# Graph attention on one core: products of two steps summed in one VectorE instruction, with a ring of four steps of K rows

## What was changed

VectorE sums the products of two consecutive steps with one instruction of 128 x 2048 elements in and 128 x 32 out, after every second multiply from step 2 on, and once more at the end of a half. Four product buffers are kept instead of two, and the ring of K rows holds four steps instead of eight, so a gather for step n waits for the multiply of step n-4 instead of n-8. The number of turns in the gather loop stays two.

```diff
-RING, V_RING = HALF, BODY
-PRODS = 2
+RING, V_RING = HALF // 2, BODY
+PRODS = 4
@@ gather_rows
-    turns = 2 * ring // HALF
+    turns = max(2, 2 * ring // HALF)
@@ score, vector
                 def add_up(n, step, s):
                     dve.wait_ge(multiplied, step)
                     nc.vector.tensor_reduce(
-                        k.edge[:, bass.ds(n * TPS, TPS), :],
-                        prod[:, s % PRODS].rearrange("p t (h d) -> p t h d", d=D), AX.X, ALU.add
-                    ).then_inc(dve_summed, 1)
+                        k.edge[:, bass.ds(n * TPS, 2 * TPS), :],
+                        prod[:, s % PRODS:s % PRODS + 2].rearrange("p r t (h d) -> p (r t) h d", d=D), AX.X, ALU.add
+                    ).then_inc(dve_summed, 2)
...
-                            multiply(step, s, half + 1)
+                            multiply(step, s, 2 * half + (s // RING + 1))
...
-                            if s > 0:
-                                add_up(n + s - 1, before, s - 1)
+                            if s > 0 and s % 2 == 0:
+                                add_up(n + (s - 2), before, s - 2)
...
-                        add_up(n + HALF - 1, step, HALF - 1)
+                        add_up(n + (HALF - 2), step, HALF - 2)
```

## The program it belongs to

```python
N, E, H, D, C, L = (2500, 40000, 8, 64, 512, 2)
for l in range(L):
    q = (x @ Wq[l] + bq[l]).reshape(N, H, D)
    k = (x @ Wk[l] + bk[l]).reshape(N, H, D)
    v = (x @ Wv[l] + bv[l]).reshape(N, H, D)
    a = (q[dst] * k[src]).sum(-1) * scale
    amax = jax.ops.segment_max(a, dst, num_segments=N)
    e = jnp.exp(a - amax[dst])
    denom = jax.ops.segment_sum(e, dst, num_segments=N)
    alpha = e / (denom[dst] + 1e-16)
    agg = jax.ops.segment_sum(alpha[:, :, None] * v[src], dst, num_segments=N).reshape(N, C)
    x = agg + (x @ Ws[l] + bs[l]) + enc
x = layer_norm(x, ln_g, ln_b)
x = jax.nn.relu(x @ W1 + b1) @ W2 + b2 + x
```

## Baseline

| | |
|---|---|
| time, median of 3 runs | 2242.29 us (2241.26 to 2244.35) |
| the profiled execution | 2240.99 us, span 2239.2 us |
| VectorE (DVE) busy | 2009.6 us, 90% |
| TensorE (PE) busy | 1878.1 us, 84% |
| GpSimd (POOL) busy | 1505.0 us, 67% |
| K gathers (L657, all_work) | 704, 668.9 us busy, 226.5 us idle before them |
| multiplies (L879) | 352, mean 1220 ns, 35.4 us idle before them |
| sums (L884) | 352, mean 1208 ns, no idle before them |

### Its profile

How to read it: one execution, slowest core, us unless ns; L and a number is a source line. 1 busy time by engine, 2 the same in 40 slices (tenths; PEclk the granted TensorE clock), 3 DMA queues, 4 the chain that set the end, 5 groups by cost and what they waited for, 6 DMA issues and landing times. The chain is left out here.

```text
span 2239.2 us, 30463 instructions
## 1 busy us (share of the span) xinstructions
PE 1878.1 (84%) x7660; PEld 1415.6 (63%) x7661; DVE 2009.6 (90%) x2398; ACT 539.9 (24%) x1070; POOL 1505.0 (67%) x1499
## 2 busy tenths in 40 slices
PE   7699998985489999996999889954998878769997
PEld 6566666663367777774666666633676555557776
DVE  7499999999899999993999999988999888878994
ACT  3133333332311111112333333332111000032222
POOL 2177777775677777774777777757777777657553
PEclk9899999997699999997999999966999999979999
DMA  8688888885778888886788888856777777641111
GB/s 321 244 270 286 291 291 279 289 286 176 222 226 262 264 264 262 264 265 221 246 283 280 292 291 278 286 179 196 211 211 210 209 211 210 192 165 57 57 48 45
DMA packets 201631, 511.52 MB, mean 228 GB/s; under 512 B 37915, under 2 KB 60571, under 8 KB 201190
## 3 DMA queue, kind: packets, MB, share of 16 engines
q0 software_dynamic: 112832, 369.71, 53.9%
q1 hardware_dynamic: 85862, 135.89, 17.6%
q10 hardware_dynamic: 2880, 5.24, 0.7%
HBM read 451.33 MB, written 59.06 MB: 228 GB/s over the span
## 5 line engine op out<-in xcount | busy, mean ns | idle before, releaser
L657 POOL DMA_INDIRECT coll_rows<-v_rows,coll_index x704 | 671.3, 954 | 224.4 <-issue 198.1
L657 POOL DMA_INDIRECT all_work<-k_rows,all_work x704 | 668.9, 950 | 226.5 <-issue 194.6
L1249 PE MATMUL coll_banks<-coll_ev,coll_hot 128*128 128x260 f32 x2816 | 683.5, 389 | 76.1 <-DVE all_work L1347 52.4
L1249 PEld LDWEIGHTS coll_banks<-coll_ev,coll_hot 128*128 128x128 f32 x2816 | 518.0, 191 | 220.3 <-DVE coll_ev L1333 121.1
L851 PE MATMUL score_q_ps<-score_q,score_hot 128*128 x1408 | 419.8, 423 | 106.0 <-DVE score_q L891 49.9
L879 DVE TENSOR_TENSOR all_work<-score_q_ps,all_work 128x1024 f32<-128x1024 f32 x352 | 428.9, 1220 | 35.4 <-issue 8.0
L1333 DVE TENSOR_TENSOR coll_ev<-coll_rows,coll_banks 128x1024 f32<-128x1024 f32 x352 | 425.7, 1210 | 36.1 <-DMA coll_rows<-v_rows,coll_index 34.2
L884 DVE TENSOR_REDUCE graph_edge<-all_work 128x1024 f32 (+1 forms) x352 | 421.8, 1208 | 0.0
L851 PEld LDWEIGHTS score_q_ps<-score_q,score_hot 128*128 128x128 f32 x1408 | 269.6, 199 | 212.8 <-issue 162.4
L959 ACT ACTIVATE score_hot<-score_local,all_iota_col 128x512 fp32r<-128x512 uint8 x176 | 127.3, 723 | 614.2 <-DVE all_work L879 581.9
L1347 DVE TENSOR_TENSOR all_work<-all_work,coll_banks 128x520 f32 x352 | 241.8, 687 | 7.4 <-PE coll_banks L1249 7.2
(11 more groups left out here) (248 smaller groups left out, 2143.8 us busy)
## 6 DMA issues: line engine op xcount, KB each, us to landing
score_xt<-x_turned SPq DMA_DIRECT2D x42, 512.0 KB, 6.5
all_work<-k_rows,all_work POOLq DMA_INDIRECT x704, 4.8
score_local<-local_dst SPq DMA_DIRECT2D x176, 64.0 KB, 6.7
coll_rows<-v_rows,coll_index POOLq DMA_INDIRECT x704, 3.7
x_turned<-keys_xt SPq DMA_DIRECT2D x20, 512.0 KB, 5.5
score_skip<-in_x SPq DMA_DIRECT2D x40, 256.0 KB, 4.9
v_rows<-score_v_out SPq DMA_DIRECT2D x40, 256.0 KB, 5.2
skip_rows<-score_skip SPq DMA_DIRECT2D x40, 256.0 KB
```

Source lines behind the costliest of these rows:

```text
L657: nc.gpsimd.indirect_dma_start(rows[:, slot, t, :], None, table, at).then_inc(arrived[slot], 16)
L1249: last = nc.tensor.matmul(sums[s % SUMS][:, part, :], m, ev[:, s % EVS, t, part * AGG // 2:(part + 1) * AGG // 2], start=t == 0, stop=t == ...
```

## Expected

VectorE sets the pace at 20.17 us a half, then GpSimd's gathers at 20.0 us. A gain of 7 us, plus 1 or 2 us for slower first halves, against 4 us of stalls gave 2238 us; range 2228 to 2254 us.

## Timing with the edit

The edit cost 4.2% of the run time.

| | before | after |
|---|---|---|
| time, median of 8 runs each | 2242.0 us | 2336.25 us (2332.27 to 2338.8) |
| ratio | | 1.0417 [1.0406, 1.0429] |
| VectorE busy | 2009.6 us | 1993.5 us |
| K gathers, GpSimd idle before them | 226.5 us | 343.3 us |
| multiplies, VectorE idle before them | 35.4 us | 138.7 us |

What follows compares the result with a forecast made beforehand.

Steps and rivals of the forecast that it cites:

- release, two issues and a median landing: K-row ring of four, score stages: about 6.5 us before VectorE reaches that step 6.4 to 9 us later; medians just fit.
- 4 us of stalls in all: Score stages: landings of 6 us or more stall VectorE, then GpSimd; 4 us allowed in all.
- That GpSimd cannot catch up: K gathers: after a late landing stalls VectorE and then GpSimd, GpSimd has no spare time to catch up.
- The strongest case against: Score stages: late landings and product buffers drained in pairs cost 0.5 us in each of 44 halves; about 2256 us.
- a floor that does not hold: Score stages: GpSimd's gathers, one every 1.25 us, take 20.0 us a half, whatever VectorE does; the change leaves this untouched.
- 0.17 us of it: Score stages: VectorE's lead over GpSimd's floor, the only part paid out; 2 layers x 21 halves gives 7 us.
- The 0.9 us itself: VectorE in score stages: joined sums and no wait for them save about 0.9 us a half, to some 19.3 us.

## Looking back

### Why the prediction was wrong

The prediction was 2238 us, with 2228 to 2254 us as its range; the kernel took 2336.25 us, against 2242.0 us before. In what follows a half is eight steps of a score stage, numbered 0 to 7, and there are 44 halves in the two layers. For each step GpSimd gathers K rows with two gathers, TensorE brings Q rows, and VectorE multiplies the two; after step 4 VectorE also splits new Q rows, for which TensorE waits before step 6. A gather for step n waits for the multiply of step n minus the lead, which in the kernel before and in the changed one is the number of steps that the ring holds.

**The main cause** is the lead of the gathers, halved from eight steps to four. With the paired sum, the ring put back to eight slots and the products in bf16 to make room, the kernel took 2222.29 us; the same kernel with GpSimd's wait set to a lead of four took 2338.79 us, within 3 us of the changed kernel. At a lead of six it took 2226.32 us. These three kernels have the rows in the same places, the same sums and the same product buffers. The loss is therefore none of theirs, but that of a loop that a lead of four no longer covers: the end of a multiply, the start of the gathers that it frees, their landing, the multiply four steps on.

**The loop was mis-sized, and this is the step that failed.** The prediction put release, two issues and a median landing at about 6.5 us against 6.4 to 9 us that VectorE has, called it just fitting, and allowed 4 us of stalls in all. The lead of four cost 114 us (2336.25 against 2222.29 us). The trace of the changed kernel shows, for the tightest steps of a half (0 to 4), 0.81 us from the multiply's end to the first gather, 1.25 us to the second, 5.3 us of landing and 0.2 us to the multiply: 7.6 us, against 6.2 us that VectorE needs. Even with the median landing of 4.9 us it would be 7.2 us, so this was no matter of rare late landings: 37 of the 44 halves wait for K rows at step 4. Three things were off. The sum of 6.5 us leaves 0.35 us for the release, about the 0.3 us between two gathers, where a release takes 0.8 us when GpSimd really stands waiting. The 0.2 us from landing to multiply was left out. And 6.5 us already exceeded 6.4 us, the lower end of the range that it was held against; measured, that end is 6.2 us, and it comes at the same place of each half. On top of this, landings of 5.3 and 7.0 us stand in one half, where the median of the stretch is 4.9 us.

The Trainium skill, in "DMA: Bandwidth & Descriptors", section "Anatomy of one DMA — SWDGE (gpsimd) path", fits the time of one DMA issued from GpSimd by 2.0 us plus its bytes over 436e3; for a gather of 256 KB that is an estimate of 2.6 us. With that in place of the 5.3 us the loop would take an estimated 4.9 us, and the lead of four would have sufficed. This case's traces do not bear it out for gathers in a busy stretch: in the changed kernel, from 160 to 400 us, it is 3.3 us at least, 4.9 us in the median and 7.6 us at most from issue to landing, with the DMA engines 79 to 82% busy. The measurement decides.

**That GpSimd cannot catch up was right, and was worth more than was paid for it.** The prediction said that a late landing stalls VectorE and then GpSimd, which has no time to spare. GpSimd starts a gather each 1.25 us, 20.0 us a half; after a late release the gathers for the next two steps come only at that pace, so the lateness at step 4 returns at step 6. The half that was read step by step took 22.35 us where the mean before was 20.17 us.

**The strongest case against, late landings and TensorE's two buffers at 0.5 us a half and 2256 us, named the mechanism** and was too small by a factor of about five: the 114 us are 2.6 us a half. Of the two parts, the K rows carry most: the multiplies wait 92.7 us for them and 36.5 us for TensorE. Moving the Q split ahead of the double sum took TensorE's wait for it from 100.4 to 29.8 us and gave back only 17 us, to 2319.38 us.

**The gain of the paired sum was real, and was under-sized by a floor that does not hold.** The prediction had VectorE's work fall by 0.9 us a half, and then paid out 0.17 us of it, as GpSimd's 20.0 us would be a floor. With the ring of eight kept, the paired sum gave 21 us, and a half took 19.78 us. No run had eight slots with fp32 products, so a share of the type is not excluded, but the mean durations of multiplies and double sums differ by 3 ns at most. GpSimd enters a stage with steps gathered ahead, so VectorE can run 0.22 us a half faster than it for 22 halves, and uses up some 4.8 us of that stock in doing so: from the second half of layer 0 to the twentieth, the time from the gather to the multiply of a step 0 fell from 15.2 to 10.9 us. A floor of a producer's pace holds for a stage only once its stock is gone.

The 0.9 us itself was somewhat too large. Of the 19.78 us, 0.33 us is a wait for TensorE at step 6; without it the half would take 19.45 us, some 0.7 us below the 20.17 us before, where the prediction had 19.3 us.

Of what was saved, part is instruction cost: one sum of 2048 elements takes 2278 ns where two of 1024 took 1208 ns each, 138 ns less. The Trainium skill, in "VectorE: DVE Perf Modes", section "The TRN2 errata — SBUF-src ops pay a fixed extra latency per instruction", has a measured fixed term of about 150 cycles, which at its 0.96 GHz is an estimate of 156 ns, paid once by each instruction; the 138 ns here agree roughly. In time it gives less, as neighbouring instructions overlap in the records: in the kernel before, two sums that followed each other took 2.25 us from the first one's start to the next multiply, and a double sum takes 2.20 us (323.13 to 325.33 us in the changed kernel).

```profile
333.84 2.33 DVE L884 TENSOR_REDUCE graph_edge<-all_work 128x1024 f32 x2
336.09 1.22 DVE L879 TENSOR_TENSOR all_work<-score_q_ps,all_work 128x1024 f32<-128x1024 f32 x1
```

More comes from a multiply that no longer waits for the sum just ahead of it: in the kernel before it started 0.10 to 0.13 us after that sum's end, after the change 0.07 us before it.

**The ring and the pairing make each other worse.** The ring alone cost 39 us (2282.3 us); on top of the paired sum it costs 114 us. With single sums VectorE needs 7.8 us from the end of a half's first multiply to the start of its fifth; with paired ones 6.2 us, as one of the sums between them is put off. In the kernel with the ring alone, step 4 waits for K rows almost nowhere; its waits, 47.5 us in all, lie at steps 6 and 7, whose gathers come at GpSimd's pace behind the late release (0.52 us where the landing took 6.2 us). So the change took half of the lead and at the same time shortened the way that the loop has to fit into.

What stays open is the exact share of the waits at step 6. In the half that was read K rows and Q rows arrive there within 0.2 us of each other, and no run took away one of them without moving the other.

### What to carry to other kernels

Before a prefetch ring is shortened, add up its loop from the trace (release while the producer truly waits, the issues of one step, the landing in the slowest place of a repeating pattern, the start of the consumer) and hold it against the consumer's shortest way over that many steps, not against its average pace. Where a ring has more lead than the loop needs, giving up some can cost nothing that is measurable (eight to six here), and the next piece can cost more than the change that it makes room for. To tell a lead from the memory behind it, keep the slots and move only the producer's wait.

### What the runs showed of the hardware

A release costs a waiting GpSimd about 0.8 us: in the changed kernel the multiply ended at 320.27 us and the gather began at 321.08 us, where two gathers with nothing to wait for lie 0.30 us apart.

TensorE's granted clock fell when it stood waiting for the Q split. These are windows of the changed kernel in the half read above; TensorE's busy time comes first behind the width of the window, the granted clock behind all the busy times:

```profile
core 0: us, PE busy (x) PEld busy (x) DVE busy (x) ACT busy (x) POOL busy (x), PEclk, DMA share, GB/s
...
328.00:330.00 2.00, 1.70 (x6) 0.85 (x5) 2.00 (x2) 0.54 (x2) 1.39 (x3) 1.00 1.00 337
330.00:332.00 2.00, 0.00 (x0) 0.00 (x0) 2.00 (x3) 0.00 (x0) 1.70 (x2) 0.90 0.82 295
332.00:334.00 2.00, 1.88 (x5) 1.50 (x6) 0.99 (x1) 0.86 (x2) 1.20 (x3) 0.50 0.97 355
334.00:336.00 2.00, 2.00 (x8) 1.63 (x7) 1.50 (x2) 1.06 (x2) 1.69 (x2) 0.74 0.98 340
```

It was busy for 1.70 us, then idle for 2.4 us, and the granted clock in the next 2 us was 0.50, which is 1.2 GHz, before it rose again. The four matmuls of step 6 took 2.07 us there, against 1.07 us at 2.4 GHz in the step before. So TensorE's wait for VectorE also made its own next matmuls longer, those whose result VectorE was to take; in that half the K rows landed still later, so it cost hardly anything there. Over the whole span of the changed kernel the mean granted clock was 0.915, and 0.943 with the split moved ahead of the sum.
